# Layer 0 of a four-layer graph network: one-hots of gathered rows made by GpSimd instead of VectorE

## The chip, the cores and the metric

One core of a Trainium2 chip runs the whole program. The metric is the device time of one execution in microseconds, as the median of several executions; the time before is 6219.92 us, the median of three (6212.79 to 6243.91).

## The reference

Four graph layers run one after the other on 6250 nodes of 128 features with 100000 edges, sorted by their target. Ahead of each layer the nodes are layer-normalized and clipped at zero; each layer's result is added to the nodes. Only layer 0 is touched here, and of it only the aggregation:

```python
msgs = x[src]
agg_sum = jax.ops.segment_sum(msgs, dst, num_segments=N)
cnt = jax.ops.segment_sum(jnp.ones((src.shape[0],), dtype=x.dtype), dst, num_segments=N)
aggs = agg_sum / jnp.maximum(cnt, 1.0)[:, None]
```

After it come a linear layer on nodes and aggregate, a spectral term, a batch norm over all nodes and a gelu. Layers 1 to 3 (relations, attention, ten steps of propagation) follow and are the larger part of the time.

## The kernel before, in words

The nodes stand in 49 tiles of 128 (`NT`). For the first 39 target tiles (`DENSE`) the kernel builds a dense adjacency of edge counts, which layer 3 uses again, and multiplies it with the nodes. For the last 10 target tiles (`POOLED`) it gathers the source row of every edge and sums the rows with one-hot matrices.

The edges of these ten tiles are 162 edge tiles of 128 edges (`EDGE_TILES`, from edge tile 620 on). They are counted in groups of four (`EG` = 4, so 41 groups) and in halves of sixteen (`EG0` = 16, so 11 halves: ten of sixteen and one of two).

The stretch around the change runs in all engines as one loop over i = 0 to 39, with these parts:

- **VectorE**, in 26 steps for each i < 39: a code row per step (`hot_code`, line 3001, a ring of 9, `HOT`) and every fourth step the source one-hots of four steps (`hot_src`, line 2997, a ring of 12). In iteration i the result of tile i - 2 is also added up (`sums_kept`, lines 2955 and 2956). At steps 6 and 20 it makes the one-hots of the groups of edge tiles that `hots_in[i]` lists (`edge_hots`, line 2964): one instruction for each edge tile compares the 256 columns of `iota_w` with the targets in `dst_near` and writes 128x256 float16 into `hot0`, a ring of 4 groups (`EHOT`). Group g waits until group g - 4 was used.
- **TensorE**, in 13 pairs of steps for each i: two builds from `hot_src` and `hot_code` (line 2071), then four products of the adjacency of tile i - 1 with the nodes (line 2080). A pair waits until the pair four before it was evacuated. At the end of iteration i stand the edge products of the tiles in `edges_in[i]` (line 2055): for each edge tile one or two matmuls of its one-hots with its gathered rows. The products of a half wait for its gathers (`edge_rows0`, `edge_rows1`), those of a group for its one-hots (`edge_hot0`). The last matmul of a group tells that it is used (`edge_used0`).
- **ScalarE** turns the counts of each pair into `made` (line 1542) and takes half of a tile's sums (line 1521).
- **SyncE** stores each finished tile of the adjacency.
- **GpSimd** issues a gather for each edge tile, 128 rows by `src_i` out of `first_rows` (line 1068), into `rows0`, a ring of two halves. The gathers of half g wait until the groups of all halves before g - 1 are used. They start when the nodes were stored (`table0`).

The edge products are dealt out so: iteration i takes the tiles up to 162 (i - 3) / 35, four or five in each iteration from 4 to 38. The places where one half ends and the next begins are:

| half h begins with tile | tile 16h - 1 in iteration | tile 16h in iteration |
|---|---|---|
| 16 (h = 1) | 7 | 7 |
| 32 (h = 2) | 10 | 11 |
| 48 (h = 3) | 14 | 14 |
| 64 (h = 4) | 17 | 18 |
| 80 (h = 5) | 21 | 21 |
| 96 (h = 6) | 24 | 24 |
| 112 (h = 7) | 28 | 28 |
| 128 (h = 8) | 31 | 31 |
| 144 (h = 9) | 35 | 35 |
| 160 (h = 10) | 38 | 38 |

All engines meet at the end of the loop, when all sums are there and a verdict is read (`judged`); layer 0 goes on from there.

Of the kernel before, what the change touches and what calls it, by code (L numbers as in the profile page):

```python
# [43 lines left out]
EG, ERING, EHOT = 4, 5, 4  # L44
# [11 lines left out]
EG0, HOT_BASE, USED_BASE = 16, 2, 3  # L56
# [4 lines left out]
UNIT = 0.125  # L61
# [24 lines left out]
ALU, ACT, AX = mybir.AluOpType, mybir.ActivationFunctionType, mybir.AxisListType  # L86
ADD, SUB, MUL, MAX, MIN = ALU.add, ALU.subtract, ALU.mult, ALU.max, ALU.min


def build(nc, t, out):  # L90
    ctx = ExitStack()
    with ctx:
        def sb(name, shape, dt=F32):
            return ctx.enter_context(nc.sbuf_tensor(name, shape, dt))

        def dram(name, shape, dt=F32):
            return nc.dram_tensor(name, shape, dt).ap()
# [18 lines left out]
        def sem(name):  # L116
            name = one_branch.get(name, name)
            if name not in names:
                names[name] = ctx.enter_context(nc.semaphore(name))
            return names[name]  # L120
# [11 lines left out]
        edge_rows = dram("edge_rows", (EP, D))  # L132
        first_rows = dram("first_rows", (NP, LO))
# [23 lines left out]
        def bc(v, n):  # L157
            return v.unsqueeze(2).to_broadcast([v.shape[0], v.shape[1], n])

        def row_bc(v, n):  # L160
            return v.unsqueeze(1).to_broadcast([v.shape[0], n, v.shape[1]])


        src_i = sb("src_i", [P, ET], I32)
# [25 lines left out]
        iota_w = arena[:, MARK + 320:MARK + 448].bitcast(BF16)  # L190
# [33 lines left out]
        dst_near = arena[:, 12096:12096 + ET - 600]  # L224
        rows0 = A[:, 0:2 * EG0 * LO].rearrange("p (s f) -> p s f", f=LO)
        hot0 = A[:, 2 * EG0 * LO:2 * EG0 * LO + EHOT * EG * P].bitcast(F16).rearrange("p (g k d) -> p g k d", g=EHOT, k=EG)
# [118 lines left out]
        edge_first = near_first[DENSE]  # L345
        EDGE_TILES = TILES - edge_first
        EGROUPS = (EDGE_TILES + EG - 1) // EG
# [77 lines left out]
        hots_in = {i: [x // EG for x in edges_in[i] if x % EG == 0] for i in edges_in}  # L425
# [5 lines left out]
        def group_size(g):  # L431
            return min(EG, EDGE_TILES - g * EG)
# [446 lines left out]
        def _(pool):  # L879
# [172 lines left out]
            for k in range(BS):  # L1052
                pool.indirect_dma_start(
                    out=dst_g[:, k, :], out_offset=None, in_=dst_rows,
                    in_offset=bass.IndirectOffsetOnAxis(ap=rows_i[:, k:k + 1], axis=0)).then_inc(sem("rows_in"), 16)
            pool.wait_ge(sem("keys_stored"), 16)
            pool.wait_ge(sem("starts_found"), 1)
            for k in range(BS):
                pool.indirect_dma_start(
                    out=keys_g[:, k, :], out_offset=None, in_=key_pad.rearrange("(n a) -> n a", a=1),  # L1060
                    in_offset=bass.IndirectOffsetOnAxis(ap=starts_i[:, k:k + 1], axis=0)).then_inc(sem("keys_in"), 16)
            pool.wait_ge(sem("table0"), 32)
            pool.wait_ge(sem("decoded"), 1)
            for x in range(EDGE_TILES):
                g = x // EG0
                if g >= 2 and x % EG0 == 0:
                    pool.wait_ge(sem("edge_used0"), USED_BASE + (g - 1) * (EG0 // EG))
                pool.indirect_dma_start(  # L1068
                    out=rows0[:, x % (2 * EG0), :], out_offset=None, in_=first_rows,
                    in_offset=bass.IndirectOffsetOnAxis(ap=src_i[:, edge_first + x:edge_first + x + 1], axis=0)  # L1070
                ).then_inc(sem(f"edge_rows{g % 2}"), 16)
            pool.wait_ge(sem("judged"), 1)
            dense = pool.value_load(verdict[0:1, 0:1], min_val=0, max_val=1)
            with pool.If(dense == 1):
# [1026 lines left out]
        def _(dve):  # L2101
            links = [0]

            def link(ins):
                links[0] += 1
                ins.then_inc(sem("dve_link"), 1)
                dve.wait_ge(sem("dve_link"), links[0])
# [158 lines left out]
            for k in range(BS):  # L2266
                a = dve.scalar_tensor_tensor(junk[:, 0:FULL + 1], samples[:, 0:FULL + 1], first_v[:, k:k + 1],
                                             ones[:, 0:1].to_broadcast([P, FULL + 1]), ALU.is_lt, MUL,
                                             accum_out=below[:, k:k + 1])
# [36 lines left out]
            def mean_scale(c, unit):  # L2306
                link(dve.tensor_scalar(mask[:, c], cnt[:, c], 1.0, None, MIN))
                link(dve.tensor_scalar(rcnt[:, c], cnt[:, c], 1.0, None, MAX))
                link(dve.reciprocal(rcnt[:, c], rcnt[:, c]))
                link(dve.scalar_tensor_tensor(rcnt[:, c], rcnt[:, c], unit, mask[:, c], MUL, MUL))  # L2310

            def mean_rows(r):
                c = slice(r * T7, (r + 1) * T7)
                return dve.tensor_tensor(nodes(C)[:, c, :], nodes(C)[:, c, :], bc(rcnt[:, c], D), MUL)
# [618 lines left out]
            for k in range(BS):  # L2933
                a = dve.tensor_scalar(code_f[:, k, :], tmp_i[:, k, :], first_v[:, k:k + 1], float(NT), SUB, MUL)
# [4 lines left out]
            for k in range(BS):  # L2939
                a = dve.scalar_tensor_tensor(junk[:, 0:P], code_f[:, k, :], limit[:, k:k + 1], ones[:, :],  # L2940
                                             ALU.is_lt, MUL, accum_out=captured[:, k:k + 1])
# [9 lines left out]
            def sums_kept(m):  # L2951
                p = place0[m]
                dve.wait_ge(sem("multiplied0"), p + 1)
                dve.wait_ge(sem("counted"), p + 1)
                dve.tensor_scalar(cnt[:, m:m + 1], lower_sum[:, p % 2, 0:1], 1.0 / UNIT, None, MUL)
                dve.tensor_tensor(nodes(C)[:, m, :], bank0_of(m)[:, 0:D], lower_sum[:, p % 2, 1:LO], ADD
                                  ).then_inc(sem("agg0"), 1)

            def edge_hots(g):
                if g >= EHOT:  # L2960
                    dve.wait_ge(sem("edge_used0"), USED_BASE + g - EHOT + 1)
                for k in range(group_size(g)):
                    x = g * EG + k
                    a = dve.tensor_scalar(hot0[:, g % EHOT, k, :], iota_w, dst_near[:, x:x + 1], UNIT, ALU.is_equal, MUL)
                a.then_inc(sem("edge_hot0"), 1)

            for i in range(DENSE + 1):
                for k in range(BK):
                    if i >= 2 and k == 12:
                        sums_kept(i - 2)  # L2970
                    if i >= 1 and k == 16:
                        for m in done_in[i - 1]:
                            sums_kept(m)
                    if i == DENSE and k == 18:
                        link(dve.tensor_reduce(facts[:, 0:1], captured[:, :], AX.X, ADD))
                        link(dve.tensor_tensor(facts[:, 0:1], facts[:, 0:1], below[:, 0:1], ADD))
                        dve.wait_ge(sem("agg0"), place0[READY * T7 - 1] + 1)
                        mean_scale(slice(0, READY * T7), 1.0 / (UNIT * SCALE))
                        for r in range(READY):
                            a = mean_rows(r)  # L2980
                        link(a)
                    if i == DENSE and k == 20:
                        sums_kept(i - 1)
                        for m in done_in[i]:
                            sums_kept(m)
                    if k in (6, 20):
                        if hots_in[i] and hots_in[i][0] == 0 and k == 6:
                            dve.wait_ge(sem("table0"), 32)
                        for g in hots_in[i][k // 20:k // 20 + 1]:
                            edge_hots(g)  # L2990
                    if i < DENSE:
                        g = i * BK + k
                        if g % SRC_AT_ONCE == 0:
                            dve.wait_ge(sem("slots_out"), g // P + 1)
                            if g >= SRC:
                                dve.wait_ge(sem("built"), g - SRC + SRC_AT_ONCE)
                            dve.tensor_tensor(hot_src[:, g % SRC:g % SRC + SRC_AT_ONCE, :], row_bc(iota_h, SRC_AT_ONCE),  # L2997
                                              bc(slot_lo[:, g // P, g % P:g % P + SRC_AT_ONCE], P), ALU.is_equal)
                        if g >= HOT:
                            dve.wait_ge(sem("built"), g - HOT + 1)  # L3000
                        dve.tensor_scalar(hot_code[:, g % HOT, 0:BW], iota_w[:, 0:BW],  # L3001
                                          slot_c[:, g // P, g % P:g % P + 1], None, ALU.is_equal
                                          ).then_inc(sem("hot"), 1)
# [78 lines left out]
```

## Time and profile before

| what | value |
|---|---|
| median of three runs | 6219.92 us |
| the profiled execution, its own time | 6214.15 us |
| its span, first to last instruction | 6212.3 us |
| TensorE busy | 4523.8 us (73%) |
| GpSimd busy | 3249.8 us (52%) |
| VectorE busy | 2550.0 us (41%) |
| ScalarE busy | 1022.2 us (16%) |
| the loop of layer 0 in this span | from about 90 to 630 us |

Times are counted from the span's start. The engines are named PE (TensorE's matmuls), PEld (its weight loads), DVE (VectorE), ACT (ScalarE), POOL (GpSimd) and SP (SyncE). A busy share over the whole span says little about layer 0, which is a tenth of it; so the stretch of the loop is read by itself. A gather on GpSimd counts as busy while its descriptors are made; the rows land later.

### The profile page before, as it was taken

The page shows a single profiled execution, that of the slowest core. Times are in us where ns is not written, and L with a number is a line of the kernel's source. Part 1 is how long each engine was busy: PE and PEld are TensorE (multiplying, and loading weights), DVE is VectorE, ACT ScalarE, POOL GpSimd, SP SyncE. Part 2 cuts the span into 40 slices and gives each one's busy share as a digit, 9 for nine tenths or more (in the row PEclk, how much of TensorE's full clock was granted, in tenths as well). Part 3 has the DMA queues.
Part 4 walks back from the last instruction along what each step waited for, and adds up shares of the span by engine and source line. Part 5 has one row for each costly group of instructions (what it writes and reads, how often), then busy time and mean ns, then how long its engine had stood idle before and what let it go on. Part 6 is the DMA issues. An engine that isn't in the chain of part 4 may idle for free.

```text
span 6212.3 us, 72322 instructions
## 1 busy us (share of the span) xinstructions
PE 4523.8 (73%) x25760; PEld 2822.0 (45%) x25760; DVE 2550.0 (41%) x8838; ACT 1022.2 (16%) x2922; POOL 3249.8 (52%) x3390
## 2 busy tenths in 40 slices
PE   3778467888775345455556788888888898888888
PEld 2556355555554334444444343444444443444344
DVE  6778434444443455555567422222222222222222
ACT  5556311111111000001123100000000000000001
POOL 3332365656654555555552455565656556465655
PEclk9888688888887566667777899999999999999999
DMA  5222222222222222222221455555555555555554
GB/s 135 75 83 78 76 53 54 53 55 56 58 55 55 69 68 72 70 70 70 66 67 41 157 170 157 170 165 166 166 162 169 169 170 165 157 167 168 162 167 136
DMA packets 455501, 686.46 MB, mean 110 GB/s; under 512 B 91793, under 2 KB 237879, under 8 KB 455120
## 3 DMA queue, kind: packets, MB, share of 16 engines
q1 hardware_dynamic: 341188, 454.71, 23.3%
q0 software_dynamic: 107584, 223.83, 13.9%
q8 instruction: 210, 3.44, 0.2%
q10 hardware_dynamic: 6364, 3.20, 0.2%
q14 instruction: 155, 1.27, 0.1%
HBM read 599.50 MB, written 82.31 MB: 110 GB/s over the span
## 4 chain that ended last, share of the span: by engine, by line
PE 41%; another core or an unknown queue 27%; DVE 19%; issue 9%; ACT 3%; DMA 1%; SPq 0%; POOL 0%; DVEq 0%; ACTq 0%
PE ps L1987 26%; PE ps L1732 5%; DVE E L2436 3%; DVE B L2516 3%; PE pt L2080 2%; DVE arena L2558 1%; PE pt L2016 1%; DVE O L3001 1%; PE pt L1700 1%; PE ps L2071 1%; PE ps L2000 1%; PE ps L1809 1%; ACT E L1542 1%; DVE scores L2997 1%
## 5 line engine op out<-in xcount | busy, mean ns | idle before, releaser
L1987 PE MATMUL ps<-arena,E 128*128 128x512 fp8e4 (+1 forms) x4900 | 1152.5, 388 | 79.2 <-issue 74.4
L1987 PE MATMUL ps<-arena,A 128*128 128x512 fp8e4 (+1 forms) x4900 | 1147.5, 386 | 67.7 <-issue 65.7
L1033 POOL DMA_INDIRECT arena<-table,src_i x810 | 776.2, 958 | 702.7 <-DMA table<-E 248.1
L998 POOL DMA_INDIRECT E<-gat_table,src_i x782 | 758.5, 970 | 637.2 <-DVE arena L2558 371.5
L1033 POOL DMA_INDIRECT arena<-x_spill,src_i x810 | 772.7, 954 | 595.3 <-issue 221.6
L983 POOL DMA_INDIRECT arena<-table,src_i x782 | 742.2, 949 | 603.4 <-PE ps L1732 220.3
L1732 PE MATMUL ps<-E,arena 128*128 128x352 f32 (+22 forms) x2932 | 784.7, 421 | 267.4 <-DVE E L2436 214.8
L1987 PEld LDWEIGHTS ps<-arena,E 128*128 128x128 f16 x4900 | 475.2, 100 | 630.1 <-issue 179.9
L1987 PEld LDWEIGHTS ps<-arena,A 128*128 128x128 f16 x4900 | 471.6, 100 | 615.6 <-issue 163.6
L1732 PEld LDWEIGHTS ps<-E,arena 128*128 128x128 f32 x2932 | 515.3, 211 | 468.5 <-DVE E L2436 258.8
L2887 DVE SCALAR_TENSOR_TENSOR C<-ps,sc_b,scores 128x128 f32<-128x128 f32 x490 | 138.8, 344 | 1271.6 <-PE ps L2000 928.8
L1809 PE MATMUL ps<-arena,B 128*128 128x144 f32 x2244 | 517.4, 378 | 68.0 <-issue 64.5
L2436 DVE SCALAR_TENSOR_TENSOR E<-arena,pt 128x512 f32<-128x512 bf16 (+5 forms) x782 | 479.7, 674 | 165.4 <-PE ps L1732 73.6
L1809 PEld LDWEIGHTS ps<-arena,B 128*128 128x128 f32 x2244 | 418.2, 251 | 91.8 <-issue 86.2
L1068 POOL DMA_INDIRECT A<-first_rows,src_i x162 | 180.0, 1111 | 348.5 <-PE pt L2055 251.2
L1475 ACT ACTIVATE O<-ps 128x512 f32<-128x512 f32 x100 | 58.6, 586 | 1797.1 <-remote 1006.9
L2080 PE MATMUL pt<-arena,E 128*128 128x258 f16 x1911 | 314.2, 287 | 32.0 <-ACT E L1542 24.1
L1542 ACT ACTIVATE E<-ps 128x490 fp8e4<-128x490 f32 (+1 forms) x507 | 298.8, 598 | 200.9 <-remote 104.8
L2873 DVE TENSOR_SCALAR rows<-w_gat,dst_f 128x54 f16<-128x54 bf16 (+17 forms) x966 | 157.0, 251 | 425.7 <-remote 310.7
L3001 DVE TENSOR_SCALAR O<-arena 128x245 bf16<-128x245 bf16 x1014 | 230.7, 282 | 124.4 <-remote 76.2
L1857 PE MATMUL pt<-ident,E 128*128 128x128 f32 x56 | 24.1, 431 | 337.2 <-ACT E L1267 266.4
L2071 PE MATMUL ps<-O,scores 128*128 128x245 bf16 x1014 | 202.2, 284 | 85.1 <-ACT E L1542 57.8
(350 smaller groups left out, 4561.4 us busy)
## 6 DMA issues: line engine op xcount, KB each, us to landing
arena<-adj SPq DMA_DIRECT2D x180, 1024.0 KB
arena<-adj SPq DMA_DIRECT2D x90, 1088.0 KB
adj<-E SPq DMA_DIRECT2D x39, 784.0 KB
arena<-table,src_i POOLq DMA_INDIRECT x1592
O<-dst_rows SPq DMA_DIRECT2D x112, 224.0 KB
arena<-adj SPq DMA_DIRECT2D x20, 768.0 KB
x_spill<-A SPq DMA_DIRECT2D x55, 256.0 KB
arena<-x_spill,src_i POOLq DMA_INDIRECT x810
```

The source lines that it names most:

```text
L983: pool.indirect_dma_start(out=rows_ring[:, k % RING, :], out_offset=None, in_=table, in_offset=bass.IndirectOffsetOnAxis(ap=src_i[:, k:k + ...
L998: pool.indirect_dma_start(out=att_rows[:, b % 3 * AB + at, :], out_offset=None, in_=gat_table, in_offset=bass.IndirectOffsetOnAxis(ap=src_ ...
L1033: pool.indirect_dma_start(out=y_rows[:, g % ERING, k, :], out_offset=None, in_=(table, x_spill)[half], in_offset=bass.IndirectOffsetOnAxis ...
L1542: act.activation(made[:, i % MADE, :, 2 * BD * q:2 * BD * q + w], ps[pair % 4][:, 0:w * NT].rearrange("p (d j) -> p j d", j=NT), ACT.Copy, ...
L1732: mm = pe.matmul(ps[m % 4][:, (lo - WD * m) * BASES:(hi - WD * m) * BASES], rows_ring[:, k % RING, :], m_ring[:, k % MS, lo - first_dst(k) ...
L1809: mm = pe.matmul(ps[i % 2][:, 0:WL2], edge_hot[:, (2 * b + half) % 3, k % AH, i % 2 * P:(i % 2 + 1) * P], weighted_rows[:, b % 2, k, :], s ...
L1987: mm = pe.matmul(chunk_banks[n % 2][:, 0:len(some) * P], y[:, i, h * D:(h + 1) * D], adj_ring[:, piece % ADJ_RING, 0:len(some), at:at + P] ...
L2071: pe.matmul(ps[pair % 4][:, h * BW:(h + 1) * BW], hot_src[:, g % SRC, :], hot_code[:, g % HOT, 0:BW], start=True, stop=True).then_inc(sem( ...
L2080: mm = pe.matmul(bank0_of(m)[:, 0:2 * LO], made[:, m % MADE, j, :], y16[:, j, :], start=(j == 0), stop=(j == NT - 1))
L2436: dve.scalar_tensor_tensor(m_ring[:, k % MS, w, :], bc(iota_h[:, w], BASES), dst_rel[:, k:k + 1], row_bc(made_c[:, c % 2, at, :], w.stop - ...
L2516: a = dve.tensor_scalar(edge_hot[:, g % 3, k, :], iota_y, dst_f[:, g * AH + k:g * AH + k + 1], None, ALU.is_equal)
L3001: dve.tensor_scalar(hot_code[:, g % HOT, 0:BW], iota_w[:, 0:BW], slot_c[:, g // P, g % P:g % P + 1], None, ALU.is_equal).then_inc(sem("hot ...
```

## The change

GpSimd makes the one-hots. Its gathers are issued by halves: half 0, then half 1, then the one-hots of half 0, then the gathers of half 2, the one-hots of half 1, and so on. The gathers of a half wait as before; a group of one-hots waits as before until the group four before it is used. The instruction is the same one, on another engine; VectorE's `edge_hots` and its calls go, and the wait for `table0` ahead of the first of them, which GpSimd has already.

```diff
-            for x in range(EDGE_TILES):
-                g = x // EG0
-                if g >= 2 and x % EG0 == 0:
-                    pool.wait_ge(sem("edge_used0"), USED_BASE + (g - 1) * (EG0 // EG))
-                pool.indirect_dma_start(
...
+            def edge_gathers(h):
+                if h >= 2:
+                    pool.wait_ge(sem("edge_used0"), USED_BASE + (h - 1) * (EG0 // EG))
+                for x in range(h * EG0, min((h + 1) * EG0, EDGE_TILES)):
+                    pool.indirect_dma_start(
+                        out=rows0[:, x % (2 * EG0), :], out_offset=None, in_=first_rows,
+                        in_offset=bass.IndirectOffsetOnAxis(ap=src_i[:, edge_first + x:edge_first + x + 1], axis=0)
+                    ).then_inc(sem(f"edge_rows{h % 2}"), 16)
+
+            def edge_hots(g):
+                if g >= EHOT:
+                    pool.wait_ge(sem("edge_used0"), USED_BASE + g - EHOT + 1)
+                for k in range(group_size(g)):
+                    x = g * EG + k
+                    a = pool.tensor_scalar(hot0[:, g % EHOT, k, :], iota_w, dst_near[:, x:x + 1], UNIT, ALU.is_equal, MUL)
+                a.then_inc(sem("edge_hot0"), 1)
+
+            halves0 = (EDGE_TILES + EG0 - 1) // EG0
+            edge_gathers(0)
+            for h in range(halves0):
+                if h + 1 < halves0:
+                    edge_gathers(h + 1)
+                for g in range(h * (EG0 // EG), min((h + 1) * (EG0 // EG), EGROUPS)):
+                    edge_hots(g)
...
-            def edge_hots(g):
-                if g >= EHOT:
-                    dve.wait_ge(sem("edge_used0"), USED_BASE + g - EHOT + 1)
-                for k in range(group_size(g)):
-                    x = g * EG + k
-                    a = dve.tensor_scalar(hot0[:, g % EHOT, k, :], iota_w, dst_near[:, x:x + 1], UNIT, ALU.is_equal, MUL)
-                a.then_inc(sem("edge_hot0"), 1)
-
...
-                    if k in (6, 20):
-                        if hots_in[i] and hots_in[i][0] == 0 and k == 6:
-                            dve.wait_ge(sem("table0"), 32)
-                        for g in hots_in[i][k // 20:k // 20 + 1]:
-                            edge_hots(g)
```

## Rows read from the trace of the kernel before

**Rows 1.** Stretches: busy us (x instructions) per engine, granted PE clock, DMA share, GB/s.
```profile
204.00:229.00 25.00, 12.45 (x89) 8.29 (x86) 12.65 (x47) 8.49 (x28) 16.12 (x16) 0.74 0.28 75
230.00:235.00 5.00, 5.00 (x35) 3.94 (x34) 4.66 (x19) 3.52 (x11) 0.00 (x0) 0.72 0.35 142
273.00:302.00 29.00, 28.14 (x235) 23.19 (x236) 28.65 (x114) 25.59 (x83) 0.00 (x0) 0.93 0.21 85
```

**Rows 2.** Groups by line, 90 to 640 us: busy, mean ns | idle before, what ended it.
```profile
L3001 DVE TENSOR_SCALAR O<-arena 128x245 bf16<-128x245 bf16 x1005 | 228.8, 282 | 124.4 <-remote 76.2 <-issue 27.0 <-PE ps L2071 20.7
...
L1068 POOL DMA_INDIRECT A<-first_rows,src_i x162 | 180.0, 1111 | 348.5 <-PE pt L2055 251.2 <-DMA table<-A 50.9 <-issue 46.3
L2997 DVE TENSOR_TENSOR scores<-arena 128x512 bf16<-128x512 bf16 x251 | 170.8, 680 | 9.4 <-remote 6.4 <-PE ps L2071 1.9 <-issue 1.2
...
L2964 DVE TENSOR_SCALAR A<-arena 128x256 f16<-128x256 bf16 x162 | 35.7, 285 | 0.0
```

**Rows 3.** GpSimd in order of time: start, duration, instruction, [idle before, what ended it].
```profile
172.93 0.94 POOL L1068 DMA_INDIRECT A<-first_rows,src_i  x1 [0.30 <-issue]
204.05 1.47 POOL L1068 DMA_INDIRECT A<-first_rows,src_i  x1 [30.18 <-PE pt L2055]
...
208.33 1.07 POOL L1068 DMA_INDIRECT A<-first_rows,src_i  x1 [0.30 <-issue]
...
223.79 0.95 POOL L1068 DMA_INDIRECT A<-first_rows,src_i  x1 [0.30 <-issue]
248.63 0.96 POOL L1068 DMA_INDIRECT A<-first_rows,src_i  x1 [23.89 <-PE pt L2055]
...
302.60 1.52 POOL L1068 DMA_INDIRECT A<-first_rows,src_i  x1 [33.41 <-PE pt L2055]
...
344.02 1.01 POOL L1068 DMA_INDIRECT A<-first_rows,src_i  x1 [19.60 <-PE pt L2055]
...
398.38 1.58 POOL L1068 DMA_INDIRECT A<-first_rows,src_i  x1 [34.48 <-PE pt L2055]
...
443.36 1.30 POOL L1068 DMA_INDIRECT A<-first_rows,src_i  x1 [23.95 <-PE pt L2055]
...
492.91 0.98 POOL L1068 DMA_INDIRECT A<-first_rows,src_i  x1 [27.88 <-PE pt L2055]
...
538.65 1.36 POOL L1068 DMA_INDIRECT A<-first_rows,src_i  x1 [25.34 <-PE pt L2055]
...
592.00 0.98 POOL L1068 DMA_INDIRECT A<-first_rows,src_i  x1 [32.52 <-PE pt L2055]
```

**Rows 4.** TensorE in order of time: edge products (L2055) and two builds (L2071).
```profile
155.45 1.04 PE L2055 MATMUL pt<-A 128*128 128x258 f16 x4 [21.94 <-DMA A<-first_rows,src_i]
...
157.55 0.62 PE L2071 MATMUL ps<-O,scores 128*128 128x245 bf16 x2
...
158.83 0.62 PE L2071 MATMUL ps<-O,scores 128*128 128x245 bf16 x2
...
283.31 0.83 PE L2055 MATMUL pt<-A 128*128 128x258 f16 x6
...
292.19 0.72 PE L2055 MATMUL pt<-A 128*128 128x258 f16 x5
...
301.94 0.72 PE L2055 MATMUL pt<-A 128*128 128x258 f16 x5
...
311.93 0.82 PE L2055 MATMUL pt<-A 128*128 128x258 f16 x6
```

**Rows 5.** GpSimd's groups by line, 0 to 100 us: the element operations nearest to a one-hot.
```profile
L884 POOL IOTA A<- 128x256 int32 x1 | 0.3, 331 | 0.1
...
L893 POOL TENSOR_SCALAR_AFFINE_SELECT ident<-ident 128x128 f32<-128x128 f32 x1 | 0.3, 283 | 0.0
```

More of the change, by code:

```diff
@@ L1063, in _ @@
             pool.wait_ge(sem("decoded"), 1)
-            for x in range(EDGE_TILES):
-                g = x // EG0
-                if g >= 2 and x % EG0 == 0:
-                    pool.wait_ge(sem("edge_used0"), USED_BASE + (g - 1) * (EG0 // EG))
-                pool.indirect_dma_start(
-                    out=rows0[:, x % (2 * EG0), :], out_offset=None, in_=first_rows,
-                    in_offset=bass.IndirectOffsetOnAxis(ap=src_i[:, edge_first + x:edge_first + x + 1], axis=0)
-                ).then_inc(sem(f"edge_rows{g % 2}"), 16)
+            def edge_gathers(h):
[20 more added lines that the diff above has]
+                    edge_hots(g)
             pool.wait_ge(sem("judged"), 1)
```

## The prediction

> **What bounds the kernel now.** First the table by stretches, for two pieces of the adjacency's build. Between gathers (273 to 302 us) VectorE is busy for 28.65 of 29 us, TensorE for 28.14, ScalarE for 25.59 and GpSimd not at all; during sixteen gathers (204 to 229 us) VectorE and TensorE are busy for about half of the 25 us and GpSimd for 16.12 [rows 1]. So outside the gathers VectorE sets the pace with TensorE just behind it, and inside them all three compute engines lose time. Next the groups by line: the 162 one-hots that the change moves take 35.7 us of VectorE, 0.22 us each, beside 228.8 us and 170.8 us of the build's own code and source rows; GpSimd idles 251.2 us for TensorE's edge products [rows 2]. That idle time is what the change wants to use. Third, GpSimd's order of time: the first 32 gathers end at 173.9 us; then eight bursts of sixteen begin at 204.05, 248.63, 302.60, 344.02, 398.38, 443.36, 492.91 and 538.65, and two last gathers at 592.00. Every burst is released by the product that frees the older half of the ring. A gather takes 0.94 to 0.95 us with 0.30 us of issue; the first burst runs from 204.05 to 224.74, 20.7 us [rows 3]. Last, TensorE's order of time: its runs of edge products stand 8.9 to 10.0 us apart where nothing gathers [rows 4].
>
> **What is removed.** VectorE loses 162 instructions of 0.22 us. All of that lies on its own full stretch: an iteration of 9.99 us (301.94 to 311.93) becomes 9.99 - 35.7/35 = 9.0 us. TensorE and ScalarE can follow: the iteration from 283.31 to 292.19 took 8.88 us [rows 4]. I take 9.0, with 8.88 and 9.99 as the ends. Over the 35 iterations with edge tiles that alone would be worth some 35 us.
>
> **What is added, and where it queues.** GpSimd is in order. Its list is now: gathers of half 0, gathers of half 1, one-hots of half 0, gathers of half 2, one-hots of half 1, and so on. The gathers of half h+1 wait until TensorE has used all of half h-1. Behind them stand the one-hots of half h, whose first group is the very next that TensorE wants. So the one-hots that VectorE used to lay ready up to four groups ahead are now begun only when TensorE runs out, and sixteen gathers stand in front of them. TensorE is in order too: while it waits for tile 16h it builds nothing, VectorE stops after nine codes, ScalarE after four pairs. Nothing covers this wait.
>
> Its length S, from the release to TensorE's restart, is 20.7 us of gathers, 0.3 us of issue and four one-hots. No row shows GpSimd making one. Its nearest operations are the 128x128 select at 283 ns, on half as many elements, and the 128x256 iota at 331 ns [rows 5]; twice the select is 0.57 us. I take 0.5 us. The low end is 0.28, the high end 0.95, the longest thing that GpSimd does here as a rule [rows 3]. S = 20.7 + 0.3 + 2.0 = 23.0 us. After the wait TensorE restarts at the lower of its two clocks: from 230 to 235 us, after such a stop, 0.72 of the clock was granted [rows 1], and at the lower level a pair of builds with its four products took 1.28 us [rows 4] where the pace of 9.0 us over 13 pairs is 0.69. Some 2 us more per restart (0 to 3), taken as four pairs at 0.59 us more each.
>
> **Where the wait falls.** Tile 16h follows tile 16h-1 in the same list of edge products for h = 1, 3, 5, 6, 7 and 8 (iterations 7, 14, 21, 24, 28, 31), so the wait is whole. For h = 2 and 4 tile 16h opens the next iteration, so one iteration of 9.0 us runs first and hides as much. Counting from burst to burst, in us:
> - h = 1, 3, 5, 7, three iterations each: 27.0 + 2 + 23.0 = 52.0 where the trace has 44.6, 41.4, 45.0 and 45.7 (sum 176.7) [rows 3]. 208.0 - 176.7 = +31.3.
> - h = 6, 8, four iterations: 36.0 + 2 + 23.0 = 61.0 against 49.6 and 53.4. 122.0 - 102.9 = +19.1.
> - h = 2, 4, four iterations with one under the gathers: 61.0 - 9.0 = 52.0 against 54.0 and 54.4. 104.0 - 108.3 = -4.3.
> - The start: the first one-hots stand behind 32 gathers, 173.9 + 0.3 + 2.0 = 176.2, where TensorE began at 155.45 [rows 4] but was held up again under the remaining gathers. Three iterations and a restart later it is 205.2 against 204.05: +1.2.
> - The end: only two gathers stand before the one-hots of half 9, 2.2 + 0.3 + 2.0 + 2 = 6.5 us, less 0.9 us in four iterations: +3.
> Sum +50 us. The gain on VectorE is inside it: without the waits the same arithmetic falls below the trace. What is gained besides is that the gathers now run while the others stand anyway: today's bursts cost them already, since three iterations of 9.99 would be 30 us and take 41 to 46.
>
> One port remains. The twelve later one-hots of each half run while VectorE works. A gather took 1.07 us at 208.33, VectorE busy, and 0.95 at 223.79, VectorE waiting [rows 3], so the two may hold each other. The low end is nothing. For the high end all 12 x 0.5 us stop VectorE: 3.5 x 9.0 + 6.0 = 37.5 us a half, less the nine codes it has ahead (some 3 us), against TensorE's 33.5; 1 to 4 us for each of ten halves, 25 us. I take nothing, since the row shows a gather held by an eighth only. The Trainium skill, SBUF — State Buffer, section "Who interferes with whom", says that a VectorE instruction with two SBUF inputs contends with a GpSimd instruction that reads SBUF; the source rows are such an instruction, and by this rule the high end would be nearer. The Trainium skill, GPSIMD Engine Reference, section "Elementwise — side-by-side cycle accounting", has a best case of about 1.8 cycles an element at 1.2 GHz: an estimate of 0.38 us for 256 elements, by which the sum would be 5 us less.
>
> The profiled execution took 6214.15 us with a span of 6212.3; the median of the three runs is 6219.92. 6214.15 + 50 = 6264; half of the 5.8 us between execution and median is added: **6267 us**.
>
> **The rivals.**
> 1. *One-hots on GpSimd are dear, by their own length or by holding VectorE.* At 0.95 us each the ten waits grow by 10 x 4 x 0.45 = 18 us, and the port gives its 25: 6267 + 43 = 6310. For it: no row prices the operation, and the gather at 208.33. Against: the select's 283 ns.
> 2. *The wait only takes the place of time lost under the gathers, not slower.* The place is the burst, the price S. It decides at S = 23.0 - 50/8 = 16.7 us, a gather every 0.9 us; then 6214, and with half of that 6240. For it: all engines lose half of these stretches today, and GpSimd's rival for a port then stands still. Against: the last gathers of the first burst, with VectorE waiting, still take 0.95 + 0.30 us [rows 3].
> 3. *The one-hots are always early and VectorE's relief stands alone*: 6214 - 36 = 6178. It could be only if the releases came a whole burst ahead of the need, and the 251.2 us of waiting on TensorE [rows 2] say the contrary.
>
> **How the numbers follow.** The forecast has 0.56, rival 1 0.22, rival 2 0.18, rival 3 0.04. Ends of the sum: one-hot 0.28 us (-9), pace 8.88 (-3), no loss of clock (-18) give 6237 together; pace 9.99 (+28) or rival 1 (+43) the upper side. Range 6232 to 6320. A change of 0.5%, 31 us, is about what a measurement of this kernel can tell from none: under 6189 is faster, over 6251 slower. Slower takes the forecast and rival 1, 0.78; same is rival 2, 0.18; faster rival 3, 0.04.
>
> **What would show it.** In the changed profile TensorE should wait some 20 us on GpSimd's one-hots about six times and some 12 us twice, with VectorE and ScalarE idle in the same stretches, each wait ending one group after the sixteenth gather. Between bursts iterations should be near 9 us. GpSimd's wait on the edge products should shrink, since bursts and one-hots fill it. It is wrong if TensorE's edge products wait for no one-hots, if a one-hot takes over 1 us, or if iterations between bursts stay at 10 us.

## The result, and the profile after

The changed kernel takes 6295.37 us (median of ten, 6270.61 to 6307.99), the kernel before 6218.95 (median of ten, 6186.85 to 6243.91): ratio 1.0115, 95% interval 1.009 to 1.0139. It is 76 us slower. The profiled execution of the changed kernel has a span of 6276.6 us.

The groups by line of the changed kernel, 90 to 720 us (columns as in [rows 2]):

```profile
L3004 DVE TENSOR_SCALAR O<-arena 128x245 bf16<-128x245 bf16 x1005 | 247.4, 306 | 218.1 <-PE ps L2087 182.0 <-remote 35.8
L1078 POOL TENSOR_SCALAR A<-arena 128x256 f16<-128x256 bf16 x162 | 204.6, 1277 | 0.3
...
L3000 DVE TENSOR_TENSOR scores<-arena 128x512 bf16<-128x512 bf16 x251 | 173.7, 692 | 1.3 <-remote 0.7 <-PE ps L2087 0.5
L1068 POOL DMA_INDIRECT A<-first_rows,src_i x162 | 161.6, 997 | 252.8 <-PE pt L2071 155.9 <-DMA table<-A 50.5 <-issue 46.3
...
L2071 PE MATMUL pt<-A 128*128 128x258 f16 x212 | 35.5, 303 | 207.0 <-POOL A L1078 207.0
```

The last row says it in one number: TensorE's edge products now wait 207 us for GpSimd's one-hots, where in the kernel before no wait for one-hots is listed. A one-hot takes GpSimd 1277 ns in the mean (204.6 us in all) where VectorE took 0.22 us of its time [rows 2]. VectorE's code rows have grown from 228.8 to 247.4 us and its idle time before them from 124.4 to 218.1 [rows 2].

The waits by length, same stretch (who waited <- for whom: us in total, times, longest):

```profile
ACT E L1558 <- PE ps L2087: 233.1, 95, 26.5
PE pt L2071 <- POOL A L1078: 207.0, 12, 25.3
...
DVE O L3004 <- PE ps L2087: 182.0, 27, 24.3
POOL A L1068 <- PE pt L2071: 155.9, 9, 22.5
```

The longest waits of ScalarE, TensorE and VectorE are nearly the same, 24.3 to 26.5 us: one stop of all three. GpSimd in order of time shows its place (columns as in [rows 3]):

```profile
159.72 20.72 POOL L1078 TENSOR_SCALAR A<-arena 128x256 f16<-128x256 bf16 x16
194.17 1.56 POOL L1068 DMA_INDIRECT A<-first_rows,src_i  x1 [13.73 <-PE pt L2071]
...
214.53 20.95 POOL L1078 TENSOR_SCALAR A<-arena 128x256 f16<-128x256 bf16 x16
249.28 1.09 POOL L1068 DMA_INDIRECT A<-first_rows,src_i  x1 [13.81 <-PE pt L2071]
...
308.32 1.50 POOL L1068 DMA_INDIRECT A<-first_rows,src_i  x1 [19.11 <-PE pt L2071]
...
363.96 1.44 POOL L1068 DMA_INDIRECT A<-first_rows,src_i  x1 [15.74 <-PE pt L2071]
...
423.94 1.32 POOL L1068 DMA_INDIRECT A<-first_rows,src_i  x1 [20.05 <-PE pt L2071]
...
479.23 1.38 POOL L1068 DMA_INDIRECT A<-first_rows,src_i  x1 [15.21 <-PE pt L2071]
...
542.86 1.06 POOL L1068 DMA_INDIRECT A<-first_rows,src_i  x1 [21.64 <-PE pt L2071]
...
597.55 1.44 POOL L1068 DMA_INDIRECT A<-first_rows,src_i  x1 [14.11 <-PE pt L2071]
...
660.79 1.06 POOL L1068 DMA_INDIRECT A<-first_rows,src_i  x1 [22.53 <-PE pt L2071]
```

Released at 194.17, GpSimd gathers until 214.5 and only then makes one-hots. TensorE in order of time has the other side of it:

```profile
193.40 0.50 PE L2071 MATMUL pt<-A 128*128 128x258 f16 x3
219.19 0.81 PE L2071 MATMUL pt<-A 128*128 128x258 f16 x3 [25.29 <-POOL A L1078]
...
274.37 1.66 PE L2071 MATMUL pt<-A 128*128 128x258 f16 x7 [0.68 <-POOL A L1078]
279.25 0.61 PE L2071 MATMUL pt<-A 128*128 128x258 f16 x2 [3.22 <-POOL A L1078]
...
289.99 0.83 PE L2071 MATMUL pt<-A 128*128 128x258 f16 x6
...
298.88 0.72 PE L2071 MATMUL pt<-A 128*128 128x258 f16 x5
...
699.14 5.65 PE L2096 MATMUL pt<-arena,E 128*128 128x258 f16 x49
```

TensorE stops in the middle of one iteration's edge products, at 193.9, and goes on at 219.19, one group after the sixteenth gather. The row at 279.25 is a second wait in one iteration. Six waits between halves are as long as the first, 24.8 to 25.3 us; they end at 219.19, 333.22, 448.74, 504.03, 567.39 and 622.44. The last product ends at 699.14 + 5.65 = 704.8 us; in the kernel before it ended at 628.6. So layer 0 lost 76.2 us in these two executions. Their spans differ by 64.3 us, so the rest, which the change does not touch, went 12 us the other way; executions of one kernel differ by more than that.

### The profile page after: what moved, and what is told of

It is laid out like the page before. It is cut to its first block, busy times and chain, and to the rows that moved or that the text cites. A ratio compares the mean times of both kernels' runs of the same rounds, so it can differ in the third digit from the quotient of the medians.

```text
span 6276.6 us, 72322 instructions
## 1 busy us (share of the span) xinstructions
PE 4494.1 (72%) x25760; PEld 2821.1 (45%) x25760; DVE 2542.5 (41%) x8676; ACT 1022.1 (16%) x2922; POOL 3431.6 (55%) x3552
## 4 chain that ended last, share of the span: by engine, by line
PE 43%; another core or an unknown queue 24%; DVE 16%; issue 9%; POOL 3%; ACT 2%; DMA 1%; ACTq 0%; DVEq 0%; SPq 0%
PE ps L2003 26%; PE ps L1748 5%; DVE E L2452 3%; PE pt L2096 3%; POOL A L1068 3%; DVE B L2532 2%; DVE arena L2574 1%; PE ps L2087 1%; PE pt L2032 1%; PE ps L1825 1%; PE pt L1716 1%; PE ps L2016 1%; POOL A L1078 1%; DVE arena L2555 1%
## 5 line engine op out<-in xcount | busy, mean ns | idle before, releaser
L3004 DVE TENSOR_SCALAR O<-arena 128x245 bf16<-128x245 bf16 x1014 | 249.4, 306 | 218.1 <-PE ps L2087 182.0
L1068 POOL DMA_INDIRECT A<-first_rows,src_i x162 | 161.6, 997 | 252.8 <-PE pt L2071 155.9
L2532 DVE TENSOR_SCALAR B<-w_gat,dst_f 128x256 f32<-128x256 bf16 x784 | 228.2, 361 | 14.9 <-remote 14.8
```

The costliest lines, as they stand in the source:

```text
L1068: pool.indirect_dma_start(out=rows0[:, x % (2 * EG0), :], out_offset=None, in_=first_rows, in_offset=bass.IndirectOffsetOnAxis(ap=src_i[:, ...
L2532: a = dve.tensor_scalar(edge_hot[:, g % 3, k, :], iota_y, dst_f[:, g * AH + k:g * AH + k + 1], None, ALU.is_equal)
```

## The experiments

The times of the kernel before differ from chip to chip (6179 to 6219 us), so each ratio is against the kernel before on the same chip. e1 to e4 ran on one chip, e5 to e8 on a second, e9 to e11 on a third.

**e1: the same one-hots on GpSimd, ahead of the gathers in its list.**

```diff
-                if h + 1 < halves0:
-                    edge_gathers(h + 1)
+                if h == 0:
+                    edge_gathers(1)
                 for g in range(h * (EG0 // EG), min((h + 1) * (EG0 // EG), EGROUPS)):
                     edge_hots(g)
+                if h >= 1 and h + 1 < halves0:
+                    edge_gathers(h + 1)
```

> The one-hots stay on GpSimd; only its list is put in another order: the four groups of half h stand ahead of the gathers of half h+1, each released when the group four before it is used. Theory (the order is the cost: the first group of a half stands behind sixteen gathers that begin when TensorE runs out): TensorE waits for no one-hots (207 us of such waits in the changed kernel go to under 20), and the time is that of the kernel before less VectorE's relief of up to 36 us, plus what GpSimd's one-hots hold VectorE: 6185 to 6220 us. Rival (the operation itself is the cost: 162 one-hots of 1.27 us on GpSimd and a port shared with VectorE): it stays above 6260 us.

Measured 6175.61 us, ratio 0.9988 (0.9972 to 1.0005). No wait of TensorE for one-hots is left among the waits, and layer 0's last product ends at 628.1 us. So the whole loss of the change is its order. But the relief of 36 us does not come either. The groups by line of e1, 90 to 720 us:

```profile
L3006 DVE TENSOR_SCALAR O<-arena 128x245 bf16<-128x245 bf16 x1007 | 254.0, 313 | 127.9 <-remote 105.8 <-PE ps L2089 21.7 <-issue 0.2
L1078 POOL TENSOR_SCALAR A<-arena 128x256 f16<-128x256 bf16 x162 | 226.2, 1411 | 48.9 <-PE pt L2073 48.5
...
L3002 DVE TENSOR_TENSOR scores<-arena 128x512 bf16<-128x512 bf16 x252 | 176.4, 700 | 7.4 <-remote 6.8 <-PE ps L2089 0.5
```

VectorE's code rows cost 254.0 us and its source rows 176.4, 31 us more than before [rows 2] with the same instructions; GpSimd's one-hots, more of them beside a VectorE at work, take 1411 ns. Most of the 35.7 us that VectorE was spared went back into its other instructions. That it is the one-hots that lengthen them can be seen within one execution. These are groups by line of the changed kernel, first from 226 to 235 us, with GpSimd at one-hots, then from 237 to 248 us, with GpSimd idle; VectorE works throughout both:

```profile
L3004 DVE TENSOR_SCALAR O<-arena 128x245 bf16<-128x245 bf16 x23 | 6.0, 325 | 0.0
L1078 POOL TENSOR_SCALAR A<-arena 128x256 f16<-128x256 bf16 x7 | 10.5, 1511 | 0.0
```

```profile
L3004 DVE TENSOR_SCALAR O<-arena 128x245 bf16<-128x245 bf16 x32 | 6.9, 276 | 0.0
```

The code row takes 325 ns beside one-hots and 276 without; two later halves give 374 against 277 and 337 against 273 (338 to 348 and 349 to 363 us, 454 to 464 and 465 to 478). The one-hots, too, take 1511 ns in the first of these stretches, and 1.13 to 1.16 us where VectorE stands.

**e2: one-hots only in the columns that are read.**

```diff
-                    a = pool.tensor_scalar(hot0[:, g % EHOT, k, :], iota_w, dst_near[:, x:x + 1], UNIT, ALU.is_equal, MUL)
+                    sides = [m % 2 for m in near(edge_first + x) if m >= DENSE]
+                    lo, hi = min(sides) * P, max(sides) * P + P
+                    a = pool.tensor_scalar(hot0[:, g % EHOT, k, lo:hi], iota_w[:, lo:hi], dst_near[:, x:x + 1], UNIT, ALU.is_equal, MUL)
```

> The changed kernel, with each one-hot made only in the 128 columns that its edge tile's products read (both halves where two node tiles are near; 50 of 162). Theory (order): the wait still stands behind sixteen gathers, and only its last part, four one-hots of 1.27 us, shrinks by some 1.5 us: 10 waits, 6275 to 6285 us. Rival (the operation and the shared port are the cost): GpSimd's 205 us of one-hots fall by a third, VectorE is held less, 6240 to 6260 us. If a one-hot's time does not depend on its columns, nothing changes: 6295 us.

Measured 6246.77 us, ratio 1.011 (1.009 to 1.0131), the changed kernel's 1.0115 again. GpSimd's groups, shapes apart, 100 to 700 us:

```profile
L1080 POOL TENSOR_SCALAR A<-arena 128x128 f16<-128x128 bf16 x112 | 106.2, 959 | 0.3
L1080 POOL TENSOR_SCALAR A<-arena 128x256 f16<-128x256 bf16 x50 | 57.3, 1158 | 0.0
```

These two means mix one-hots made while VectorE stands with others beside a VectorE at work. While it stands, one of 128 columns takes 0.71 us (159.2 to 164.8 us) and one of 256 takes 1.14 (219.85 to 224); beside a VectorE at work one of 128 takes 1.42 (231.6 to 235.8), nearly as much as one of 256 in the changed kernel. And of the four one-hots that end a wait only one or two are narrow. So from release to restart TensorE's six long stops last 23.7 to 24.6 us instead of 24.5 to 25.0: half a microsecond less and not 1.5. That is too little to be seen in the time. The rival's 6240 to 6260 us holds the measured time, but only because this chip's kernel before takes 6179: beside the 6219 of the first chip that range is a ratio of 1.003 to 1.007, and the measured interval lies above it.

**e3: four gathers, not sixteen, ahead of a half's first group** (`edge_gathers(h + 1, part)` issues a quarter of a half).

```diff
...
+            edge_gathers(1)
             for h in range(halves0):
-                if h + 1 < halves0:
-                    edge_gathers(h + 1)
-                for g in range(h * (EG0 // EG), min((h + 1) * (EG0 // EG), EGROUPS)):
-                    edge_hots(g)
+                for part in range(EG0 // EG):
+                    g = h * (EG0 // EG) + part
+                    if h >= 1 and h + 1 < halves0:
+                        edge_gathers(h + 1, part)
+                    if g < EGROUPS:
+                        edge_hots(g)
```

> The changed kernel, with GpSimd's list cut finer: four gathers of half h+1, one group of half h, and so on, so that four gathers and not sixteen stand ahead of a half's first group. Theory (order): each wait of TensorE is 4 x 1.25 + 0.3 + 4 x 1.27 = 10.4 us in place of some 25, eight waits, 120 us less; twelve gathers of each burst then run beside the builds again, which cost up to 14 us a burst in the kernel before: 6175 to 6265 us. Rival (the operation is the cost): the same 162 one-hots, 6280 us and more.

Measured 6174.91 us, ratio 0.9992 (0.9975 to 1.0009). TensorE's longest wait for one-hots is 10.4 us, as worked out, and the total 88.7. Waits of that size remain, and still the time is that of the kernel before: gathers cut finer give something back besides, and e4 shows how much.

**e4: the kernel before, its gathers released by fours.**

```diff
-                if g >= 2 and x % EG0 == 0:
-                    pool.wait_ge(sem("edge_used0"), USED_BASE + (g - 1) * (EG0 // EG))
+                if g >= 2 and x % EG == 0:
+                    pool.wait_ge(sem("edge_used0"), USED_BASE + (x - 2 * EG0) // EG + 1)
```

> The kernel before, with its gathers released by groups of four (when the group eight before is used) and not by halves of sixteen; the same gathers and the same one-hots on VectorE. It measures what gathers cost the builds. Theory A (the slow stretch begins only after some seven gathers in a row, as the bursts of the kernel before show): without long bursts it is not reached, eight bursts of 10 to 14 us go, 6105 to 6140 us. Theory B (each gather costs the builds its share, 0.9 us): no change, 6210 to 6225 us.

Measured 6090.64 us, ratio 0.9858 (0.9837 to 0.988): 89 us faster with the same instructions and two lines of waits. Theory B falls, and the ratio lies in theory A's range, which is 0.982 to 0.987 beside the first chip's 6219. Layer 0's last product ends at 535.6 us instead of 628.6. What is left can be seen where two groups were freed in one iteration and eight gathers went in a row. GpSimd of e4 in order of time, first and last of the eight:

```profile
228.35 0.98 POOL L1068 DMA_INDIRECT A<-first_rows,src_i  x1 [4.54 <-PE pt L2055]
...
237.39 1.23 POOL L1068 DMA_INDIRECT A<-first_rows,src_i  x1 [0.30 <-issue]
```

and VectorE of e4 in the same stretch:

```profile
233.69 0.66 DVE L3001 TENSOR_SCALAR O<-arena 128x245 bf16<-128x245 bf16 x3
236.93 0.29 DVE L3001 TENSOR_SCALAR O<-arena 128x245 bf16<-128x245 bf16 x1 [2.58 <-remote]
...
239.76 0.29 DVE L3001 TENSOR_SCALAR O<-arena 128x245 bf16<-128x245 bf16 x1 [1.75 <-remote]
```

VectorE runs freely for five gathers, then stands for 2.58 and 1.75 us until they are over. Groups of four by themselves leave VectorE no such wait.

**e5: e1's order with gathers by fours** (`edge_hots(g)`, then the gathers of group g + 4).

> One-hots on GpSimd in the order of e1 (no wait of TensorE), and the gathers released by groups of four as in e4: four one-hots, four gathers, and so on. Theory (GpSimd's one-hots and VectorE's instructions hold each other, which ate VectorE's relief in e1): nothing is won over e4, ratio to the kernel before 0.983 to 0.989, and VectorE's code rows take over 300 ns as in e1. Rival (the relief was only hidden behind the bursts in e1): it shows once the bursts are gone, ratio 0.979 to 0.983.

Measured 6120.77 us, ratio 0.9853 (0.9829 to 0.9877). The ratio is that of e4, and VectorE's code rows take 329 ns. By the ratio alone this does not settle it, since e4 ran on another chip and e7 and e11 below show one kernel 0.007 apart on two chips, more than the 36 us of the relief. The start has a fault of its own besides: the first one-hots stand behind 32 gathers, two of them slow ones of 8.6 and 8.0 us, and TensorE waits 44.3 us for them.

**e6: the kernel before, gathers by eights** (`x % (2 * EG)`, two groups waited for).

> The kernel before with its gathers released by eights, between its sixteens and the fours of e4 (ratio 0.986). Theory A (the builds go slow only after some five gathers in a row): two bursts of eight lose about 4 to 5 us each where one of sixteen lost 14.5, so a third to a half of e4's gain, ratio 0.991 to 0.995. Theory B (only the groups of four keep clear of something else, such as the stores of the adjacency): no gain, 0.998 to 1.002. Theory C (the gain is TensorE's earlier rows and has nothing to do with the length of the burst): as e4, 0.986.

Measured 6135.36 us, ratio 0.9877 (0.9854 to 0.9899). The interval reaches neither the range of A nor that of B, and it holds C's 0.986. In the profile the last product ends at 579.5 us, half of e4's gain, as A wants; by the medians, on another chip, eights give 0.0123 of e4's 0.0142. C falls by the trace of the kernel before all the same: between 90 and 640 us TensorE waits for gathered rows once, at the start, 21.9 us [rows 4], so rows that come earlier have nothing to give behind it. So shorter bursts are better than sixteens, and the gain does not need fours; where the slow stretch begins e6 does not settle.

**e7 and e11: each gather four builds after the last; e11 is e7 once more.**

```diff
-                if g >= 2 and x % EG0 == 0:
-                    pool.wait_ge(sem("edge_used0"), USED_BASE + (g - 1) * (EG0 // EG))
+                if g >= 2:
+                    if x % EG == 0:
+                        pool.wait_ge(sem("edge_used0"), USED_BASE + (x - 2 * EG0) // EG + 1)
+                    i = next(i for i in edges_in if x - 2 * EG0 in edges_in[i]) + 1
+                    pool.wait_ge(sem("built"), min(i * BK + 4 * (x - 2 * EG0 - edges_in[i - 1][0] + 1), DENSE * BK - 1))
```

> The kernel before with each gather released by itself, four builds of the adjacency after the last, so that two groups that are freed in one iteration no longer make eight in a row. Theory A (gathers in a row are what costs): the slow pieces that e4 has left, five to six of some 5 us, go too: ratio 0.980 to 0.984. Theory B (the number of gathers and not their spacing): as e4, 0.986.

> e7 once more, on the chip of e9 and e10, so that the three can be compared. It should repeat its ratio of 0.9785 within 0.003.

Measured 6074.52 us, ratio 0.9785 (0.9764 to 0.9805), and on another chip 6127.92, ratio 0.9852 (0.9827 to 0.9878). One kernel, two intervals that do not meet: a difference of 0.007 between two chips tells nothing here. Whether single gathers are better than fours stays open.

**e8: e5 with e2's narrow one-hots.**

> e5 with each one-hot made only in the columns that are read (112 of 162 have 128 columns; such a one took 959 ns beside builds and one of 256 took 1158 in e2). Theory (VectorE is held in proportion to GpSimd's time in one-hots): GpSimd's one-hots take a fifth less, VectorE gets back some 5 us, ratio 0.001 under that of e5 and within its interval; VectorE's code rows get shorter again, 295 to 305 ns. Rival (VectorE is held once for each of GpSimd's instructions): code rows as long as in e5.

Measured 6101.41 us, ratio 0.9808 (0.9785 to 0.9831). Code rows take 313 ns against 329 in e5, so what VectorE loses falls with GpSimd's time in one-hots (1124 ns each against 1310), though less than expected (295 to 305). The ratio lies 0.0045 under that of e5, on the same chip with intervals that just meet; more than the 5 us worked out, and not explained.

**e9 and e10, beside e11: the idea of the change at its best.** e9 is e7 with narrow one-hots on VectorE; e10 has them on GpSimd, in e5's order, the first ones behind sixteen gathers only, and gathers spread as in e7.

> e7 (one-hots on VectorE, gathers one by one between builds) with each one-hot made only in the columns that are read. VectorE sets the pace between gathers, a one-hot of 256 columns costs it 0.22 us, 112 of 162 are halved: if a narrow one takes 0.13 us, 10 us less than e7. Rival (its fixed part is all of it): as e7.

> The best case for the change's idea: one-hots on GpSimd, narrow, in the order without waits, the first ones ahead of the second half's gathers, and the gathers one by one between builds as in e7. Theory (GpSimd's one-hots hold VectorE as long as they relieve it): no faster than e9, difference of the ratios from 0 to +0.006. Rival (the relief of up to 36 us shows once no burst and no wait covers it): 0.003 to 0.006 under e9.

Measured 0.9825 (0.9805 to 0.9844) for e9, 0.9849 (0.983 to 0.9868) for e10, 0.9852 for e11. e10 is not faster than e9. e9 and e11 are not told apart either: a narrow one-hot saves VectorE less than was expected, 0.20 us against 0.22 and not 0.13. The groups by line, shapes apart, 90 to 640 us, first of e9, then of e10:

```profile
L3006 DVE TENSOR_SCALAR O<-arena 128x245 bf16<-128x245 bf16 x1005 | 227.6, 284 | 34.7 <-remote 23.6 <-PE ps L2074 11.0
L2969 DVE TENSOR_SCALAR A<-arena 128x128 f16<-128x128 bf16 x112 | 22.6, 266 | 0.0
...
L2969 DVE TENSOR_SCALAR A<-arena 128x256 f16<-128x256 bf16 x50 | 11.4, 296 | 0.0
```

```profile
L3010 DVE TENSOR_SCALAR O<-arena 128x245 bf16<-128x245 bf16 x1006 | 252.2, 313 | 44.8 <-PE ps L2093 32.3 <-remote 11.7 <-issue 0.3
L1083 POOL TENSOR_SCALAR A<-arena 128x128 f16<-128x128 bf16 x112 | 106.2, 959 | 0.9
L1083 POOL TENSOR_SCALAR A<-arena 128x256 f16<-128x256 bf16 x50 | 67.1, 1353 | 0.3
```

VectorE saves 22.6 + 11.4 = 34.0 us of one-hots in e10 and pays 24.6 of them back in its code rows and 5 in its source rows (175.8 us against 170.7). TensorE still waits 23.3 us for one-hots in e10, 8.5 at the longest, so a better place for them may be worth a little; of the relief itself 4 us are left.

## Why the prediction was right or wrong

The forecast was 6267 us for a kernel that takes 6295, inside its range of 6232 to 6320; it lies 48 us over the median before, the measured time 76. The way and the main mechanism, TensorE's stops behind sixteen gathers, were right; the sum is a third short, and some of its nearness is luck, as the start, where two slow gathers came and went with the execution, hides 11 us of the miss. By its own steps, from burst to burst of the two profiles:

| term | forecast | measured |
|---|---|---|
| the start, to the first burst | +1.2 | -9.9 (194.17 against 204.05) |
| h = 1, 3, 5, 7 | +31.3 | +44.0 (220.7 against 176.7) |
| h = 6, 8 | +19.1 | +24.0 (126.9 against 102.9) |
| h = 2, 4 | -4.3 | +10.7 (119.0 against 108.3) |
| the end, from the last burst | +3 | +7.4 (44.0 against 36.6) |
| sum in layer 0 | +50 | +76.2 |

- **The wait and its place: right. Its count: right for the six whole ones.** Each of these runs from the product that frees a half to one group after the sixteenth gather. Of the two that were to be some 12 us, that of h = 4 was 17.45 us and that of h = 2 only 0.68 (the row at 274.37): in that burst the builds beside the gathers were slow, as in the kernel before, and TensorE came to tile 32 only as its one-hots were ready. e1 shows that the loss is the order: with the order turned round, the same one-hots cost nothing net.
- **The price of a one-hot: wrong, and outside its bounds.** The step was "twice the select is 0.57 us. I take 0.5 us", up to 0.95. The four that end each of the six whole waits took 1.13 to 1.16 us each, and the mean of all is 1.28, since the later ones run beside VectorE. It is also the one of the prediction's signs of being wrong that came true, "if a one-hot takes over 1 us". From release to restart it makes 25.0 us (194.17 to 219.19) where the forecast has 23.0, though the gathers took 0.4 us less than its 20.7. Over the four h = 1, 3, 5, 7 that is 7.2 of the 12.7 us by which they are off, and 3.7 of the 4.9 us of h = 6 and 8. The other 5.5 us of the four lie behind the restart, 30.1 us (219.19 to 249.28) to 30.7 where the forecast has 29.0. The Trainium skill, GPSIMD Engine Reference, section "Elementwise — side-by-side cycle accounting", has a best case of about 1.8 cycles an element, by which the prediction estimated 0.38 us; the trace has 1.13 us at the least, about three times that.
- **One kind of wait was missed.** Iterations 11 and 18 (h = 2 and 4) hold the beginning of two groups. The second group is four one-hots later, some 5 us, and TensorE reached it at once: the wait of 3.22 us at 279.25 and one of 2.72 at 394.31. With 25.1 and 26.0 us from release to restart in place of 23.0 that makes up 11 of the 15 us by which the term is off.
- **The pace of 9.0 us: right** where GpSimd has finished: 289.99 to 298.88 is 8.89 us.
- **The start: wrong.** The second and third gather took 9.4 and 8.8 us in the profile before and 1.4 and 1.1 in the one after. Of the experiments e5 and e8 show such gathers (8.6 and 8.0 us), and e4, whose start is that of the kernel before, does not; e7 has three of about 10 us in the middle of its loop. So they come with some executions and are not the change's doing; why is open. The forecast carried them over.
- **The port: a cost of this kind is there, and it was taken at nothing.** VectorE's code rows rise from 282 to 306 ns, to 313 in e1 and 329 in e5, and within one execution from 276 to 325 as soon as one-hots run beside them. In the changed kernel TensorE hardly waits for it (1.6 us for code rows in all, by the list of waits); in e1 and e10 the code rows take back 25 us of the 34 to 36 that VectorE was spared, which is the price of up to 25 us that rival 1 put on it. That the two engines hold each other is shown; that a port is the reason is not shown by a run. The Trainium skill, SBUF — State Buffer, section "Who interferes with whom", says that a VectorE instruction with two SBUF inputs contends with a GpSimd instruction that reads SBUF. The source rows, which have two, rose by 12 ns (680 to 692), and the code rows, with one tensor input, by 24.

Rival 1's dear one-hots came true beside the forecast's mechanism, not in place of it; rival 2 fell, since sixteen gathers took 20.3 us (194.17 to 214.5) with TensorE standing throughout.

## What to carry to other kernels

When work moves to an in-order engine that also issues transfers, write that engine's new list out and look at what stands ahead of the first piece that somebody waits for; here sixteen gathers stood there, and turning two blocks round is worth 1.3% (1.0115 to 0.9988). An engine's idle share says nothing about when it is idle: GpSimd was idle until the moment the one-hots were due. Transfers that an engine issues in a long row are worth cutting finer: two lines of waits gave 1.4% here (e4). And an operation that no row of the trace prices should get a range far wider than its nearest rows when it lies on the path ten times.

## What the runs showed of the hardware

- Gathers in a row slow the builds, and not in proportion to their number: released by sixteen, eight and four, the same 162 gathers give ratios of 1, 0.9877 and 0.9858 (eights and fours on different chips). The engines run on for some five gathers, then mostly stand until the burst is over. The DMA engines are busy for 0.28 of such a stretch [rows 1], so in the mean they are far from full.
- In such a stretch TensorE's signals arrive late. ScalarE and VectorE of the kernel before in the first burst wait for builds that TensorE has long finished:

```profile
216.71 0.59 PE L2071 MATMUL ps<-O,scores 128*128 128x245 bf16 x2 [2.11 <-ACT E L1542]
...
220.21 0.29 DVE L3001 TENSOR_SCALAR O<-arena 128x245 bf16<-128x245 bf16 x1 [3.78 <-remote]
...
221.63 0.66 ACT L1542 ACTIVATE E<-ps 128x490 fp8e4<-128x490 f32 x1 [4.98 <-remote]
...
222.41 0.59 PE L2071 MATMUL ps<-O,scores 128*128 128x245 bf16 x2 [2.74 <-issue]
```

  No build ended between 217.30 and 222.79 us, yet the trace records signals of builds (`built`) at 220.19 and 221.61, and each engine goes on 0.02 us after one. Of the 49 signals of a finished sum (`multiplied0`) in this execution, 39 are recorded 0.013 to 0.015 us after their product; the other ten are the ones given during the eight bursts, and they come 4.7 to 10.0 us late. That is why the profile, which finds no work ending near the signal, puts these waits down to "remote". Why a burst of gathers holds the signals back no run shows.
- A one-hot of 256 columns takes GpSimd 1.14 us and one of 128 takes 0.71 (e2, VectorE standing): an estimate from these two is 3.3 ns a column and 0.29 us besides. Beside a VectorE at work the means are 1.3 to 1.5 us for 256 columns in the changed kernel and 1.42 for 128 in e2. VectorE does the same in 296 and 266 ns, and pipelined in 0.23 and 0.20 us (e9).
- TensorE stood from 193.9 to 219.2 us and then went on at the lower of its two levels, 1.2 GHz, for about 3 us. The stretches of the changed kernel (columns as in [rows 1]):

```profile
194.00:219.00 25.00, 0.00 (x0) 0.00 (x0) 2.40 (x9) 0.07 (x1) 20.23 (x20) 0.59 0.27 74
219.00:222.00 3.00, 2.81 (x14) 2.04 (x15) 1.62 (x6) 1.13 (x4) 3.00 (x4) 0.50 0.00 0
222.00:226.00 4.00, 4.00 (x36) 3.44 (x35) 4.00 (x12) 3.56 (x11) 4.00 (x4) 0.93 0.02 4
```

  The granted clock is 0.50 in the first three microseconds after the stop and 0.93 in the four behind them; 14 matmuls went in the three and 36 in the four. A pair of builds with its products took 1.28 us (219.78 to 221.06) there, so the forecast's 2 us for each restart is of the right size.
